# Residual sums on VectorE, another order in a step, and biases folded into layer-normed weights

### What does this kernel compute?

```python
# layer 0
x = x + relu(adj_normed @ (layernorm(x) @ g0W + g0b))
h = layernorm(x)
x = x + shared_mlp(h) + top2_of_4_experts(h, gates=h @ gW + gb)   # first products: sW1, sb1 and eW1, eb1
# layer 1
x = x + relu(adj_normed_with_loops @ (layernorm(x) @ g1W + g1b))
t = layernorm(x)
x = x + t + sum over the top 2 of 8 experts of weight * (gelu(t @ w1 + b1) @ w2 + b2)   # routed by t
```

### What was edited?

- The biases g0b, g1b, sb1, eb1 and gb are no longer added by a matmul of each pair. At the start TensorE forms bias minus column sum for each of these weights, and VectorE adds 1/256 of it to every row of the weight; the transposed, normed rows get 1 added to every element while they are split in high and low parts. As a normed row sums to zero, the product is the same. Only sb2 keeps its matmul.
- The start is staged: only g0 is folded and split ahead of the first step, the other weights in it.
- `conv_out` scales and rectifies in the bank, and VectorE adds the bank to `x`; GpSimd's sum is gone.
- On TensorE the second half of convolution M1 goes behind EP1 and the gate products G, and the last product O1 takes its two banks one after the other. On VectorE the statistics of M0's sum go between two expert halves, the gating goes ahead of the rest of the routing's small operations; ScalarE's `norm` and `conv_out` are moved to match.

```diff
+        def fold_products(i):
+
+            for name, o in fold_places(i):
+                yield o, bias_row(*BIAS_OF[name]), [by_expert[:, :, k, :] if name == "eW1" else by_k(name)[:, k, :] for k in range(KD)]
+
+        def fold_views(i):
+
+            for name, o in fold_places(i):
+                if name == "eW1":
+                    for k in range(KD):
+                        yield by_expert[:, :, k, :], o.rearrange("p (e n) -> p e n", e=E0)
+                else:
+                    yield by_k(name), o.unsqueeze(1).to_broadcast([P, KD, BIAS_OF[name][1]])
...
+            def high_lifted(job, n, dst):
+
+                full(job, n)
+                nc.scalar.activation(dst, ps[BANK[job]][:, :], ACT.Copy, bias=LIFT).then_inc(hi_done[BANK[job]], 1)
...
-            def conv_out(job, n, dst, gph, d):
-
+            def conv_out(name, n, gph, d):
+
+                job = f"{name}g{gph}"
                 full(job, n)
                 for i in range(2):
+                    half = ps[BANK[job]][:, i * D:(i + 1) * D]
                     t = 2 * gph + i
-                    ins = nc.scalar.activation(dst[:, t, :], ps[BANK[job]][:, i * D:(i + 1) * D], ACT.Relu, scale=d[:, t:t + 1])
-                ins.then_inc(bank_free[BANK[job]], 1)
+                    ins = nc.scalar.activation(half, half, ACT.Relu, scale=d[:, t:t + 1])
+                ins.then_inc(conv_scaled[name], 1)
...
+                        conv_out("M0", a, q, dsc[slot(a)][:, 0, :])
+                    if k[1] == 0 and k[2] == 0:
+                        for i in range(1, 4):
+                            split_high(i)
                 if C_:
                     for i in range(KD):
-                        high(f"xT2k{i}", c, xThY[:, i, :])
+                        high_lifted(f"xT2k{i}", c, xThY[:, i, :])
                 if B:
                     for i in range(2):
                         high(f"E1e{i}", b, hh[:, 2 + i, :], ACT.Relu)
                     high("S2", b, s2h[:, :], ACT.Relu)
+                if A:
+                    if k[1] == 0 and k[2] == 0:
+                        act.wait_ge(w_ready, 7)
+                        act.wait_ge(mb_kept, 2 * 16)
+                    norm(a, "1", x[slot(a)], xnB)
                 if B or D_:
...
                 if C_:
-                    for q in range(2):
-                        conv_out(f"M1g{q}", c, xnY, q, dsc[slot(c)][:, 2, :])
-                    if k[1] == 0 and k[2] == STEPS - 2:
-                        weights_high(0)
-                        weights_high(1)
+                    conv_out("M1", c, 0, dsc[slot(c)][:, 2, :])
                 if B:
                     expert_out(1, b)
                     for i in range(2):
 
                         act.wait_ge(gated, val(b, 2, i + 1))
                         nc.scalar.activation(gh[:, i, :], ps[BANK[f"G{i}"]][:, :], ACT.Copy).then_inc(gh_ready, 1)
+                if C_:
+                    conv_out("M1", c, 1, dsc[slot(c)][:, 2, :])
+                if k[1] == 0 and k[2] == STEPS - 2:
+                    weights_high(0)
+                    weights_high(1)
                 if starts(k):
                     lead_rows(nxt)
-                if A:
-                    norm(a, "1", x[slot(a)], xnB)
...
+            def low_lifted(job, n, dst, hi):
+
+                dve.wait_ge(hi_done[BANK[job]], val(n, HI_USES[BANK[job]], HI_USE[job]))
+                V.scalar_tensor_tensor(out=dst, in0=ps[BANK[job]][:, :], scalar=LIFT, in1=hi, op0=ALU.add, op1=ALU.subtract)\
+                    .then_inc(bank_free[BANK[job]], 1)
...
+            def residual(n, name, q):
+
+                job = f"{name}g{q}"
+                dve.wait_ge(conv_scaled[name], val(n, 2, q + 1))
+                half = x[slot(n)][:, 2 * q:2 * q + 2, :].rearrange("p a b -> p (a b)")
+                V.tensor_tensor(half, half, ps[BANK[job]][:, :], ALU.add).then_inc(bank_free[BANK[job]], 1)
+
+            def summed(n, name):
+
+                for q in range(2):
+                    job = f"{name}g{q}"
+                    dve.wait_ge(bank_free[BANK[job]], val(n, USES[BANK[job]], USE[job] + 1))
...
-                yield
+                yield "gates"
                 if D_:
...
+            def fold(i):
+
+                dve.wait_ge(fold_sum, i + 1)
+                for ins in [V.scalar_tensor_tensor(out=w, in0=sums, scalar=1.0 / (LIFT * D), in1=w, op0=ALU.mult, op1=ALU.add)
+                            for w, sums in fold_views(i)]:
+                    pass
+                ins.then_inc(folded, 1)
+
+            def split_low(i):
+
+                lo, hi = W0_SPLIT[i:i + 2]
+                dve.wait_ge(w_hi, i + 1)
+                V.tensor_tensor(w0l[:, lo:hi], stage[:, lo:hi], w0h[:, lo:hi].bitcast(fp32), ALU.subtract).then_inc(w_ready, 1)
...
                 for i in range(KD):
                     if C_:
-                        low(f"xT2k{i}", c, xTlY[:, i, :], xThY[:, i, :].bitcast(fp32))
+                        low_lifted(f"xT2k{i}", c, xTlY[:, i, :], xThY[:, i, :].bitcast(fp32))
                     go()
-                for i in range(2):
-                    if B:
-                        low(f"E1e{i}", b, hl[:, 2 + i, :], hh[:, 2 + i, :].bitcast(fp32), ALU.max)
-                    go()
+                if A:
+                    for q in range(2):
+                        residual(a, "M0", q)
+                if B:
+                    low("E1e0", b, hl[:, 2, :], hh[:, 2, :].bitcast(fp32), ALU.max)
+                go()
+                if A:
+                    summed(a, "M0")
+                    stats(a, "1", x[slot(a)])
+                if B:
+                    low("E1e1", b, hl[:, 3, :], hh[:, 3, :].bitcast(fp32), ALU.max)
+                go()
+                if B:
+                    low("S2", b, s2l[:, :], s2h[:, :].bitcast(fp32), ALU.max)
+                go()
                 if starts(k):
                     dve.wait_ge(x_loaded[slot(nxt)], x_value(nxt))
                     stats(nxt, "0", x[slot(nxt)])
                     degree_factors(nxt)
-                if B:
-                    low("S2", b, s2l[:, :], s2h[:, :].bitcast(fp32), ALU.max)
-                go()
+                if k[1] == 0 and k[2] == 0:
+                    for i in range(1, 3):
+                        fold(i)
+                    other_biases()
+                    for i in range(1, 4):
+                        split_low(i)
+                    gate_weights()
                 for q in range(2):
...
                     go()
-                go()
-                for _ in chain:
-                    pass
-                if A:
-                    dve.wait_ge(x1_ready, val(a, 2, 2))
-                    stats(a, "1", x[slot(a)])
-                if starts(k):
-                    scales(nxt)
+                for mark in chain:
+                    if mark == "gates":
+                        break
                 if B:
                     for i in range(2):
                         job = f"G{i}"
                         job = f"G{i}"
                         dve.wait_ge(gh_ready, val(b, 2, i + 1))
                         V.tensor_tensor(gl[:, i, :], ps[BANK[job]][:, :], gh[:, i, :].bitcast(fp32), ALU.subtract).then_inc(bank_free[BANK[job]], 1)
+                if C_:
+                    residual(c, "M1", 0)
                 if starts(k):
                     lead_rows(nxt)
+                    scales(nxt)
                 if C_:
-                    dve.wait_ge(x3_ready, val(c, 2, 2))
+                    residual(c, "M1", 1)
+                for _ in chain:
+                    pass
+                if C_:
+                    summed(c, "M1")
                     stats(c, "3", x[slot(c)])
                 if starts(k):
...
-                ins = V.tensor_copy(gWp[:, :, half * E0:(half + 1) * E0], w0(half, "gW", 0, KD * E0).bitcast(fp32).rearrange("p (k e) -> p k e", k=KD))
-            ins.then_inc(w_ready, 1)
+            fold(0)
+            split_low(0)
 
             over_steps(dve, step)
...
                     send(e)
                 if A:
-                    residual(a, "M0", xnA, x1_ready)
+                    power(a, "1", T)
                 if starts(k):
                     power(nxt, "0", 12)
-                if A:
-                    power(a, "1", T)
                 if C_:
-                    residual(c, "M1", xnY, x3_ready)
                     power(c, "3", T)
...
                         o = ps[BANK[job]][:, i * D:(i + 1) * D]
-                        mm(o, ones_r[:, 0:P], brow[:, B0[bias]:B0[bias] + D], start=True, stop=False)
                         for k in range(KD):
                             cols = slice(t * P, (t + 1) * P)
-                            ins = mm3(o, (h[:, k, cols], l[:, k, cols]), W(w, k * D, D), False, k == KD - 1)
+                            ins = mm3(o, (h[:, k, cols], l[:, k, cols]), W(w, k * D, D), k == 0, k == KD - 1)
                     filled(job, ins)
...
```

(131 more changed lines are left out.)

61 lines of the change are left out of this document (42 added, 19 removed).

### What does the profiler show before the change?

One profiled execution on the slowest core, in us unless ns is written; L12 is line 12 of the kernel. 1 busy time (PEld: TensorE's weight loads), 2 busy tenths in 40 slices (PEclk: granted clock), 3 DMA queues, 4 the chain that ended last, 5 costly groups with the idle time before them and its releaser, 6 DMA issues. The chain is left out here.

```text
span 2080.1 us, 46413 instructions
## 1 busy us (share of the span) xinstructions
PE 1940.8 (93%) x14153; PEld 1796.4 (86%) x14154; DVE 1375.2 (66%) x4575; ACT 1253.7 (60%) x2743; POOL 961.6 (46%) x926
## 2 busy tenths in 40 slices
PE   2899999999999999999999999998599999999997
PEld 2789888889899888888889988986399999999997
DVE  5567787777777787777877778756755555433332
ACT  3566666656676666666666666644256656555564
POOL 2124443443445444444434544343344444677777
PEclk9899999999999999999999999998599999999999
DMA  5101112111121111111111111003343434677775
GB/s 152 31 21 42 42 42 63 55 50 42 43 65 60 43 42 42 64 59 45 42 43 67 57 42 42 32 32 112 93 124 122 130 120 134 135 125 127 125 129 73
DMA packets 125382, 151.38 MB, mean 73 GB/s; under 512 B 17986, under 2 KB 112752, under 8 KB 125171
## 3 DMA queue, kind: packets, MB, share of 16 engines
q1 hardware_dynamic: 84902, 79.92, 13.9%
q0 software_dynamic: 38720, 67.82, 13.4%
q10 hardware_dynamic: 1552, 1.09, 0.2%
HBM read 76.70 MB, written 74.15 MB: 73 GB/s over the span
## 5 line engine op out<-in xcount | busy, mean ns | idle before, releaser
L1161 POOL TENSOR_TENSOR rs<-vp,minus_half 128x4 f32<-128x4 f32 (+1 forms) x128 | 174.8, 1365 | 680.2 <-DVE vp L728 575.0
L1186 POOL DMA_INDIRECT routed<-pay,idx x248 | 240.7, 970 | 87.9 <-issue 87.9
L1221 POOL DMA_INDIRECT out<-ysb,isel x136 | 211.0, 1552 | 69.2 <-issue 52.7
L1114 DVE TENSOR_TENSOR hTl<-bank,hTh 128x512 fp32r<-128x512 f32 x136 | 94.1, 692 | 199.1 <-ACT hTh L663 199.1
L1218 POOL DMA_INDIRECT out<-ysb,isel x136 | 133.9, 985 | 172.4 <-DVE ysb L1124 147.6
L663 ACT ACTIVATE hTh<-bank 128x512 fp32r<-128x512 f32 x136 | 81.3, 598 | 218.3 <-PE bank L1469 218.3
L706 DVE SCALAR_TENSOR_TENSOR hl<-bank,hh 128x512 fp32r<-128x512 f32 x192 | 128.1, 680 | 123.4 <-ACT hh L480 121.4
L719 DVE BATCH_NORM_STATS2 st<-x 128x6 f32<-128x256 f32 x512 | 177.4, 408 | 3.0 <-DMA x<-in_x 1.7
L1249 PE MATMUL bank<-w1h,gTh 128*128 x544 | 166.4, 306 | 1.2 <-DVE gTl L1108 0.7
L1108 DVE SCALAR_TENSOR_TENSOR gTl<-bank,gTh 128x512 fp32r<-128x512 f32 x136 | 94.0, 691 | 98.1 <-ACT gTh L653 97.1
L1251 PE MATMUL bank<-w1h,gTl 128*128 x544 | 154.9, 285 | 0.0
(11 more groups left out here) (262 smaller groups left out, 6988.9 us busy)
## 6 DMA issues: line engine op xcount, KB each, us to landing
g<-routed SPq DMA_DIRECT2D x272, 130.5 KB, 2.3
adj<-in_adj SPq DMA_DIRECT2D x31, 512.0 KB, 4.7
x<-in_x SPq DMA_DIRECT2D x31, 512.0 KB, 4.0
out<-ysb,isel POOLq DMA_INDIRECT x272, 3.6
routed<-cst SPq DMA_DIRECT2D x32, 130.5 KB, 3.4
routed<-pay,idx POOLq DMA_INDIRECT x256, 3.9
w1l<-in_w SPq DMA_DIRECT2D x16, 256.0 KB, 6.2
adj<-in_adj ACTq DMA_DIRECT2D x1, 512.0 KB, 5.3
```

The lines of the kernel that those rows point to most:

```text
L1114: V.tensor_tensor(hTl[v][:, :], ps[4 + v][:, :], hTh[v][:, :].bitcast(fp32), ALU.subtract).then_inc(hT_lo, 1)
L1161: G.tensor_tensor(rs[q][:, 0:cols], vp[q][:, 0:cols], minus_half[:, 0:cols], ALU.pow).then_inc(pow_ready[q], 1)
L1186: G.indirect_dma_start(out=routed[i], out_offset=bass.IndirectOffsetOnAxis(ap=idx[s][:, i, t:t + 1], axis=0), in_=pay[s][:, t, :], in_offs ...
L1221: G.indirect_dma_start(out=out, out_offset=at, in_=ysb[q][:, i, :], in_offset=None, bounds_check=TOK - 1, oob_is_err=False, compute_op=ALU ...
```

### What were the times without the change?

| what | value |
| --- | --- |
| median of three runs | 2080.88 us |
| profiled execution: time, span | 2082.34 us, 2080.1 us |
| busy in the span: PE, DVE, ACT, POOL | 93%, 66%, 60%, 46% |
| busy from 60 to 1350 us (the steps): PE | 1250.64 of 1290 us |
| the same stretch: DVE, ACT, POOL | 976.10, 834.65, 539.60 us |
| second stage, 1480 to 2080 us: PE | 564.47 of 600 us |
| granted clock of PE, 600 to 1350 us | 1.00 |
| one step, from a statistics block of `x` (L719) at 603.14 us to the same block at 645.33 us | 42.2 us |
| that statistics block on DVE, until its variance is written (L728) | 603.14 to 605.36 us |
| one step, DVE: first low part of xT2 (L704), last write of `cb` (L846) | 629.25, 643.33 us |
| idle of DVE between these two | 0.22 and 1.03 us |
| preparation of all weights ends (`gWp`, L1050); first transposes (L1261) | 27.45 us; 31.50 us |

### What was predicted before the run?

The prediction took TensorE to bound the steps: 92 us gained from bias matmuls (72), half the 20.1 us gating wait and the start (10), against 16 to 48 us of new waits. It forecast 2010 us, range 1975 to 2050.

### Did it help?

The kernel now needs 3.0% more time.

The kernel became slower: 2143.84 us, median of four runs (2139.61 to 2146.59), against 2081.85 us (2078.77 to 2084.12) for the kernel before on the same chip; the ratio is 1.0297 with a 95% interval of 1.0271 to 1.0323. The profiled execution took 2139.61 us.

What follows compares the result with a forecast made beforehand.

Steps and rivals of the forecast that it cites:

- In the steps TensorE is the limit: Steps, 60 to 1350 us: TensorE was taken as the bound, busy 1250.64 of 1290 us, VectorE 976.10 us.
- the 72 us for the bias matmuls: TensorE in the steps: removing 256 narrow and 192 wide bias matmuls gains 28 + 44 us, about 2.3 us per step.
- The granted clock stays at 1.00: TensorE in the steps: clock of 1.00 noted for the kernel before; no change of it was forecast.
- VectorE's stretch up to the gate weights grows by 2 to 3 us, and TensorE waits 0.5 to 1.5 us per step: From low parts of xT2 to gate weights: 14.1 us with 1.25 us idle grows; new TensorE waits total 16 to 48 us.
- The sums are 0.68 us each, and GpSimd's lighter load is worth nothing directly: VectorE takes over four bank sums of 0.68 us per step; relieving GpSimd brings no direct gain.
- The gating wait shrinks by half, since the gating goes ahead of the small routing operations: Last product's wait for the gating, 20.1 us in all, may shrink by half.
- The start gains 10 us: Kernel start: first product, at 36.7 us before, no longer waits for every weight; estimated 10 us less.
- The second stage stays: Second stage, after the steps: claimed to stay as it is.
- The way to the other side, that VectorE's longer stretch sets the step, near 2090 us: Steps: 3.5 us added on VectorE, nothing hidden, loses the bias gain and 0.5 us more; chance of slower 0.06.
- 2010 us: Whole kernel: predicted time, range 1975 to 2050 us; chance of faster by over 0.2% 0.91.
- 92 us: Whole kernel: gain from bias matmuls, gating wait and start together, were TensorE alone to set the pace.
- 16 to 48 us of waits: Steps: new TensorE waits of 0.5 to 1.5 us per step, estimated from VectorE's longer stretch before the gate weights.

### Why was the prediction wrong?

**The main cause.** What TensorE has to compute does not set the step. It is set by a ring of work that passes through the in-order queues of VectorE, GpSimd and ScalarE: the low parts of one product lead through the gate weights and the gating to the statistics of `x`, from there over GpSimd's root and ScalarE's norm to the next low parts. The change put the four residual sums of a step, two of the first convolution (M0) and two of the second (M1), into VectorE's queue on that ring and moved the statistics of M0's sum ahead of the gate weights. In a step of each kernel without clock losses, the way from the first low part to the variance of the router's statistics took 25.87 us instead of 24.27, and the way from there to the next low part about the same as before, 17.68 against 17.94 us. The step without clock losses grew from 42.31 to 43.75 us, 43 us over thirty steps. With M1's sum alone back on GpSimd it was 42.7 to 42.8 us (kernel 2126.86 us), with all of M0's part back, sum, statistics and ScalarE's norm, 42.55 us (2096.80 us), and with both, the order of before and only the biases folded, 42.27 us (2097.72 us). Each part alone gives back 0.8 to 1.2 of the 1.44 us, so their prices overlap; which piece of M0's part counts stays open. The rest, some 19 of the 62 us that thirty pairs lost, is put down to TensorE's clock: 0.97 of full speed instead of 1.00, with 18 stretches at half clock in the steps where the kernel before had one. What brings the clock down stays open.

Point by point:

- *"In the steps TensorE is the limit"*, as it is busy 97% of them: this is the step that failed, and the 72 us for the bias matmuls fell with it. With the biases folded and nothing else moved, the undisturbed step was 42.27 us against 42.31, and matmuls of the same number and width, put back into the kernel after, left it at 43.84 against 43.75. TensorE's work nearly filled the ring, and so it looked like the limit; what was taken out became idle time, 2.82 instead of 1.19 us per step with the biases folded alone. The Trainium skill, Trainium Kernel Development and Optimization, section Performance Expectations, calls matmul busy time a bad measure of how close a kernel is to roofline, since matmuls are pipelined, and MFU and the busy share of weight loads the good ones. This trace agrees that busy time misleads (97%, and 2.3 us of matmul less per step gained nothing); but the kernel before has 667 of 750 us of weight loads, 89%, which would have pointed at TensorE just as well.
- *The granted clock stays at 1.00*: not said, but assumed. It fell to 0.97, and with the same number of matmuls put back into the kernel after, without use, it rose to 1.00 and the kernel was 21 us faster. The Trainium skill, Perfetto Trace Analysis, section Matmul Optimizations, says that the matmul engine scales power with its use and should get its matmuls back to back; that run agrees. Idle matmuls in TensorE's waits gained 21 us as well, but left the clock at 0.98 with 0.42 us of idle per step, so gaps alone don't explain it here.
- *VectorE's stretch up to the gate weights grows by 2 to 3 us, and TensorE waits 0.5 to 1.5 us per step*: the place was right. The stretch grew by 0.70 us only (13.91 to 14.61), in part since 1.25 us of VectorE's idle time went and a small operation that GpSimd's sum had held up gave back 1.0 us; TensorE's idle time grew by 2.0 us per step. The error was to set these waits against a gain that was not there, and to ask only how long TensorE waits, not how long VectorE's own way round is.
- *The sums are 0.68 us each, and GpSimd's lighter load is worth nothing directly*: the first is true, the second is not. While GpSimd added M0's sum, an operation of VectorE took 1.21 us that takes 0.21 us without it. And M1's two sums stand where VectorE's lateness counts, between the gating and the statistics; that stretch grew from 5.81 to 7.66 us and was not in the prediction.
- *The gating wait shrinks by half, since the gating goes ahead of the small routing operations*: the wait is gone, but for another reason. The small operations still stood ahead of the gating (the last at 631.17, the gating at 632.69), as VectorE waited for the gate products there. With M1's second half ahead of these products again, the wait was back at 18.1 us.
- *The start gains 10 us*: the first product came at 22.24 us instead of 36.69, but the first pair ended 2.9 us later (100.5 against 97.6 us). ScalarE's norm of M0's sum, moved ahead in its queue, waits there for the last weights, and TensorE stood idle for 20.48 us ahead of the next pair's transposes; with M0's part as before they started 10.2 us earlier. TensorE's timeline of the start, kernel after, then with M0's part as before:

```profile
22.24 0.55 PE L1348 MATMUL bank<-w0h,xThA 128*128 128x256 f32 x1 [0.65 <-DVE ATl L759]
...
56.27 1.97 PE L1360 MATMUL bank<-cst,xnA 128*128 128x128 f32 x8 [20.48 <-ACT xnA L550]
```

```profile
46.06 1.97 PE L1368 MATMUL bank<-cst,xnA 128*128 128x128 f32 x8 [9.69 <-ACT xnA L551]
```

- *The second stage stays*: nearly, 648.6 against 653.2 us from the last pair to the end.
- *The way to the other side, that VectorE's longer stretch sets the step, near 2090 us*: the nearest to the truth, with a loss of 0.5 us per step where 1.44 us were measured, and no word on the clock. Its own terms, 3.5 us added against 2.3 us of bias matmuls, would have made the loss 1.2 us.
- *2010 us*: 2081 less 92 us and plus the middle of 16 to 48 us of waits would have been 2021 us; the slip is small beside the miss of 134 us.

### What carries over to other kernels?

An engine that is busy 97% of a step need not set it: follow one step round from an instruction to its own next occurrence, over all queues, and see which idle times stay the same. Work may leave an idle engine for a faster one and still cost time, if its new place is in a queue on that ring; here 0.68 us sums on VectorE took the place of sums on a GpSimd that was less than half busy, though one of those had held VectorE up for 1.0 us. And before matmuls are taken out of a nearly full TensorE, it is worth a run with only that change, since the idle time can come back as a lower clock.

### What was not expected of the hardware?

- Less work on TensorE made the kernel 0.7% slower: with only the biases folded and their matmuls gone, the granted clock in the middle of the steps was 0.98 instead of 1.00, 14 stretches at the 1.2 GHz level came in place of one, and the kernel took 2097.72 us beside 2083.21. A stretch lasted 3.4 or 6.8 us, and most steps with one of 3.4 us were 1.8 to 2.1 us longer (44.0 to 44.4 us).
- Idle matmuls that compute nothing gained 21 us, whether they stood at the places of the removed ones (2122.39 us, clock 1.00, 6 stretches) or in TensorE's waits (2122.57 us, clock 0.98, 16 stretches). What makes the difference in the clock between these two stays open.
- GpSimd's sum of two SBUF tiles held up a small operation of VectorE that began while it ran: 1.21 us (before) and 1.99 us (M0's part as before) instead of 0.21 us, ending about 0.1 us after the sum. Why is not shown.
